# The ring of moving rows in the lag products: row first, or phase first

**Trace summary.** One profiled execution on the slowest core, in us unless ns is written; L12 is line 12 of the kernel. 1 busy time (PEld: TensorE's weight loads), 2 busy tenths in 40 slices (PEclk: granted clock), 3 DMA queues, 4 the chain that ended last, 5 costly groups with the idle time before them and its releaser, 6 DMA issues.

```text
span 1201.4 us, 16038 instructions; the slowest of 8 cores (1197.1 to 1201.4 us)
## 1 busy us (share of the span) xinstructions
PE 1181.8 (98%) x6388; PEld 990.1 (82%) x6388; DVE 978.4 (81%) x1152; ACT 583.0 (49%) x982; POOL 134.2 (11%) x245
## 2 busy tenths in 40 slices
PE   7999999999999999999999999999999999999998
PEld 6888888777777777777777777777799999999998
DVE  3477755699999999999899999998874786777887
ACT  4133333566565656575657666563120344333455
POOL 2011102001010101010101011010200111111100
PEclk9999999999999999999999999999998999999999
DMA  9889985375757576665756575546949878877524
GB/s 237 231 227 246 235 200 180 92 167 154 205 139 184 137 198 146 189 154 161 168 167 160 156 181 146 152 99 140 287 135 246 262 249 252 263 254 242 194 115 161
DMA packets 44170, 225.57 MB, mean 188 GB/s; under 512 B 6940, under 2 KB 8197, under 8 KB 28054
## 3 DMA queue, kind: packets, MB, share of 16 engines
q0 software_dynamic: 20704, 119.95, 39.7%
q1 hardware_dynamic: 23130, 101.53, 28.7%
q10 hardware_dynamic: 262, 3.07, 0.8%
HBM read 147.10 MB, written 77.41 MB: 187 GB/s over the span
## 4 chain that ended last, share of the span: by engine, by line
PE 87%; DVE 9%; ACT 2%; issue 1%; DMA 1%; ACTq 0%; DVEq 0%
PE banks L770 48%; PE banks L1035 15%; PE banks L970 10%; PE banks L786 8%; DVE v_sum_a L1094 4%; DVE v_sum_b L1094 3%; PE banks L755 1%; PE banks L843 1%; DVE x_turned L1080 1%; PE banks L891 1%; PE banks L862 1%; PE banks L822 1%; DMA v_x<-in_lag_t 1%; ACT x_turned L1426 1%; ACT v_last_tap L1492 0%
## 5 line engine op out<-in xcount | busy, mean ns | idle before, releaser
L770 PE MATMUL banks<-x_moving,x_turned 128*128 128x480 f32 x3072 | 756.8, 402 | 0.0
L770 PEld LDWEIGHTS banks<-x_moving,x_turned 128*128 128x128 f32 x3072 | 582.2, 190 | 156.2 <-issue 66.0
L1094 DVE SCALAR_TENSOR_TENSOR v_sum_b<-v_rows_b,v_dw,v_sum_b 96x1024 f32<-96x1024 f32 (+1 forms) x161 | 271.5, 1710 | 16.3 <-ACT v_sum_b L1488 13.7
L1094 DVE SCALAR_TENSOR_TENSOR v_sum_a<-v_rows_a,v_dw,v_sum_a 96x1024 f32<-96x1024 f32 (+2 forms) x168 | 273.0, 1648 | 11.1 <-ACT v_sum_a L1488 7.8
L1608 ACT ACTIVATE y<-banks,bias_all 128x128 f32<-128x128 f32 x384 | 109.3, 367 | 162.2 <-PE banks L1035 162.2
L1426 ACT ACTIVATE x_moving<-x_turned_raw 128x768 fp32r<-128x768 f32 x110 | 87.7, 836 | 119.1 <-PE banks L770 113.6
L1356 DVE TENSOR_TENSOR bands<-constants,spread 128x264 f32<-128x264 f32 x384 | 140.7, 425 | 0.8 <-PE banks L1035 0.2
L786 PE MATMUL banks<-v_x,w_fold 96*96 96x512 f32 x256 | 131.5, 594 | 2.1 <-ACT v_rows_a L1466 2.1
L1080 DVE TENSOR_TENSOR x_turned<-x_turned_raw,x_turned 128x1152 fp32r<-128x1152 f32 x64 | 86.4, 1350 | 52.8 <-ACT x_turned L1426 52.8
L970 PE MATMUL banks<-out_w,v_in 97*128 97x128 f32 x1016 | 124.4, 282 | 0.6 <-DVE x_even L1313 0.6
L970 PEld LDWEIGHTS banks<-out_w,v_in 97*128 97x128 f32 x1016 | 121.0, 198 | 0.8 <-issue 0.7
(11 more groups left out here) (227 smaller groups left out, 661.5 us busy)
## 6 DMA issues: line engine op xcount, KB each, us to landing
x_turned_raw<-in_x_tiles SPq DMA_DIRECT2D x64, 576.0 KB, 7.3
v_x<-in_x POOLq DMA_DIRECT2D x48, 768.0 KB, 10.9
v_in<-v SPq DMA_DIRECT2D x32, 768.0 KB, 6.0
v<-v_last_tap POOLq DMA_DIRECT2D x31, 768.0 KB, 10.9
x_in<-in_x_blocks SPq DMA_DIRECT2D x24, 768.0 KB, 8.3
out<-y POOLq DMA_DIRECT2D x72, 256.0 KB, 5.3
v<-v_sum_a POOLq DMA_DIRECT2D x16, 768.0 KB, 7.4
v<-v_sum_b POOLq DMA_DIRECT2D x16, 768.0 KB, 7.5
```

The costliest lines, as they stand in the source:

```text
L770: ins = nc.tensor.matmul(bank(k)[:, 0:LAGN], xt[:, slot, start:start + 128], xm[:, first:first + 5, p * C:(p + 1) * C], start=(r == 0 and ...
L1094: return nc.vector.scalar_tensor_tensor(made, rows, v_dw[:, t:t + 1], made, ALU.mult, ALU.add)
```

**Old kernel.**

| | us |
|---|---|
| median of 3 runs | 1202.93 |
| lowest and highest run | 1200.61, 1306.14 |
| span of the profiled execution, slowest core | 1201.4 |
| spans of the 8 cores | 1197.1 to 1201.4 |
| TensorE (PE) busy | 1181.8 (98%) |
| weight loads (PEld) busy | 990.1 (82%) |
| VectorE (DVE) busy | 978.4 (81%) |
| ScalarE (ACT) busy | 583.0 (49%) |
| lag products, L770 | 3072 matmuls, the first at 22.5, the last at 828.7 |
| share of L770 in the chain that ended last | 48% |

**Computes.**

```python
x = x + _L0_conv_ref(_gn(x), qkv_w, qkv_dw_w, proj_w)
# _L0_conv_ref: a 1x1 convolution to q, k and v, a depthwise 3x3 over each, then
q = q / jnp.maximum(jnp.linalg.norm(q, axis=-1, keepdims=True), EPS)
k = k / jnp.maximum(jnp.linalg.norm(k, axis=-1, keepdims=True), EPS)
attn = jax.nn.softmax(jnp.einsum('bhcn,bhdn->bhcd', q, k) * scale, axis=-1)
out = jnp.einsum('bhcd,bhdn->bhcn', attn, v)      # 6 heads of 16 channels
# and a 1x1 projection of out
x = x + _L1_conv_ref(_gn(x), ...)                 # depthwise 3x3, its weights made from the pooled image
```

**Patch.** The ring changes from (slot, phase, channel) to (phase, slot, channel). Its size, the slots, the doubled rows and every wait stay. A product moves one run of 480 elements of a partition, where it moved five runs of 96, 768 elements apart. The copy that fills a slot writes eight runs of 96 elements, 960 apart, where it wrote one of 768.

```diff
-M_ROW = PHASES * C
...
-        xm = sb("x_moving", [128, M_RING + 4, M_ROW], f32r, turned_stage)
+        xm = sb("x_moving", [128, PHASES, M_RING + 4, C], f32r, turned_stage)
...
                     ins = nc.tensor.matmul(bank(k)[:, 0:LAGN], xt[:, slot, start:start + 128],
-                                           xm[:, first:first + 5, p * C:(p + 1) * C],
+                                           xm[:, p, first:first + 5, :].rearrange("p s c -> p (s c)"),
                                            start=(r == 0 and p == 0), stop=(r == BH - 1 and p == PHASES - 1))
...
-                inner = raw[:, row % RAW_RING, HALO * C:(HALO + PHASES) * C]
+                inner = raw[:, row % RAW_RING, HALO * C:(HALO + PHASES) * C].rearrange("p (t c) -> p t c", c=C)
                 slot = row % M_RING
                 if slot < 4 and row >= M_RING:
-                    copy(xm[:, slot + M_RING, :], inner)
-                copy(xm[:, slot, :], inner).then_inc(xm_written, 1)
+                    copy(xm[:, :, slot + M_RING, :], inner)
+                copy(xm[:, :, slot, :], inner).then_inc(xm_written, 1)
```

**Outcome.** Over 7 runs of each, the changed kernel took 1197.27 us in the median and the kernel before 1202.33. The ratio leaves out three runs in which the cores of one die ran longer at a lower granted clock (1306.14 us before, 1238.50 and 1314.56 changed), which the medians include. The profiled execution of the changed kernel spans 1195.7 us on its slowest core (the 8 cores 1191.2 to 1195.7), where that of the kernel before spanned 1201.4. The mean granted clock is 0.995 on the slowest core of either, so between these two the clock plays no part.

What follows compares the result with a forecast made beforehand. The prediction took TensorE to bound the lag products at 220 ns each. Its terms summed to about 0, less a few us, giving 1198 us, 8 times in 10 between 1164 and 1206.

Steps and rivals of the forecast that it cites:

- about 0, less a few us: Whole kernel: the summed effect of the new read order, the few us only should a little of the 20 ns lie in the runs.
- a mechanism worth 41 us: Lag products: fp32 neighbours hide what jumps cost; 28 us with V work plus 13 us before it; about four in ten.
- What bounds the stage: Lag products, 3072 matmuls: TensorE is busy throughout and bounds the stage, one product following the other every 220 ns.
- I take the 20 ns as a price of this kind of product: Lag products: the 20 ns above the 200 for 480 columns at 2.4 GHz belong to the product, not its runs.
- Extra runs show no cost there: Band products: four runs of 32 follow at 112 ns, as loads with one run of 128 do, so extra runs are free.
- The strongest way to the other side: Lag products: interval falls toward 203 ns, 17 × 3072 = 52 us, capped, time near 1162 us; about four in ten.
- The cap by VectorE: Part with V work, 620 us: VectorE, busy for 190.9 of 200 us, limits the gain there to 5%, 28 us.
- ScalarE's copies: Copy filling the ring: eight runs of 96 cost nothing on the path; such a tail copy takes 836 ns, the contiguous 837.

**Why the prediction was right, and where it was off.**

The main cause: with one run of 480 elements in place of five of 96, a lag product follows the other after 218.1 ns in place of 220.0. 1.9 ns x 3072 products = 5.8 us in a stage that TensorE bounds; the stage became 5.3 us shorter and the kernel 0.35% faster (ratio 0.9965, 0.9953 to 0.9977). With gaps of 8 elements put between the five rows in the new layout, the products were back at 220.4 ns and the gain was gone (ratio 1.0027).

The forecast was 1198 us and 1197.27 were measured, and that they lie so close is in part luck. The prediction's sum was "about 0, less a few us", from a kernel at 1202.93; nothing in it sized the 5 us between, and a mechanism worth 41 us stood beside it at four in ten.

- **What bounds the stage: right.** The prediction took the time from product to product, 220 ns, as what sets the stage, and the stage followed it in every layout: 798.2 us at 216.9 ns, 800.9 at 218.1, 806.6 at 220.1.
- **"I take the 20 ns as a price of this kind of product", not of its runs: right for most of them.** 18 of the 20 stay with a single run. By the products cut to 288 columns, which follow each other after 132.4 ns, about 14 of the 18 grow with the columns (0.446 ns each in place of 0.417) and about 4 come with each product; this is an estimate from two lengths. Stationary slices of 96 columns instead of 128 made a load 27 ns shorter and the gap 0.7 ns at most, the stage not at all (800.8 us for 800.9), so the length of the weight load doesn't set them. The Trainium skill, page "TensorE: Matmul & The Clock Gate", section "Back-to-back issue gap", gives a warm gap of N / 2.4 + 2.5 ns for a product by itself, by which 480 columns would take 202.5 (an estimate). The products of 480 fp32r columns here don't agree: the least mean gap of any layout was 216.9.
- **"Extra runs show no cost there", carried over from the band products: the step that missed.** The band products of the second layer read four runs of 32 in fp32 and follow each other after 112 ns, as those with one run of 128 do; from that the prediction took the five runs here as free. They were not: 1.9 of the 20 ns went. That was allowed for only as "less a few us", and it is the whole outcome. The groups that the prediction divided, of 7 and 6 loads with lengths to 0.01 us, could not have told 1.9 ns from nothing. The start times of the whole trace before can: over at least 700 gaps of each kind, products with four runs follow each other after 111.7 and 111.9 ns (the two tiles that they read), those with one run after 111.7. So the comparison held for fp32 products, and it did not carry over. The fp32 products take 0.87 ns a column and the lag products 0.45; what is hidden at the one rate need not be at the other. This reason is only argued: the runs show that the layout counts at the faster rate, not why.
- **The strongest way to the other side had its mechanism in small.** It held that the jumps cost 17 ns a product and the time would be near 1162 us. The direction was right, the size nine times too large. And there is no fixed price of each jump: ten runs of 48 gave 220.1 ns, twenty runs of 24 gave 216.9, less than the one run, and 1194.86 us.
- **The cap by VectorE: right in kind, not needed.** The prediction said that VectorE, busy for 190.9 of 200 us, would stop a large gain in the part with V work at 28 us. With 5.8 us to gain VectorE came to 191.7 and stopped nothing. With 288 columns in place of 480, 263 us of product time were taken away and that part became 33 us shorter, VectorE at 198.2 of 200. The part before it, for which the prediction named no cap, gave back 2 to 14 us of some 63 there: the products waited for the copies into the ring, with the DMA engines busy all the time from 60 to 120 us.
- **ScalarE's copies: right.** Written as one run of 768 a copy took 837 ns, as eight of 96 it takes 834, as 32 of 24 it took 835.

What stays open is why these address patterns differ by up to 3.5 ns a product. Neither their number of runs, nor the distance of the runs, nor the levels of steps puts the measured gaps in order. The mean gaps are the same on all 8 cores to 0.01 ns, which speaks against traffic of the moment. Which addresses follow each other, and how they lie to those of the weight loads, is left, and no run here takes it apart.

**What to carry to other kernels.**

Where TensorE bounds a stage, take the time from one matmul to the next from the starts of a long group in the timeline, not from the mean length of one, and multiply what a change does to it by the count: here 1.9 ns gave 5.8 us, the stage became 5.3 us shorter and the kernel 4 to 5 us faster. Take the group long enough for the effect that is looked for: lengths to 0.01 us over six gaps hide 2 ns. Before spending work on the part of such a gap that lies above the columns, cut the columns once and look at the slope and the rest; it parts roughly what grows with the columns from what comes with each product. A neighbour with another element type is weak evidence for what an access pattern costs, and a few layouts tried are better than a rule on runs.

**What the runs showed of the hardware that was not expected.**

- An fp32r product of 480 columns took 216.9 to 220.4 ns from start to start at a granted clock of 1.00, depending on how its moving rows lay in the ring. In each layout the mean early in the stage was the same on all 8 cores to 0.01 ns.
- fp32 products of 128 columns took 111.7 ns with one moving run and 111.7 and 111.9 with four.
- Products that read twenty runs of 24 elements (96 bytes) followed each other faster than with 480 elements in one run: 216.9 against 218.1 ns, ratios to before of 0.9951 (0.9934 to 0.9967) and 0.9965 (0.9953 to 0.9977). The gaps are clear of each other; the intervals of the whole times overlap.
- A weight load that was 27 ns shorter gave back 0.7 ns of the gap at most, and nothing of the stage.
- In the profiled execution of the changed kernel the windows of the lag products show a granted clock of 1.00, and the means over the whole span are 0.995 to 0.998 on the eight cores. The Trainium skill, page "TensorE: Matmul & The Clock Gate", section "Seeing it yourself", tells of a limit at 13/16 of the clock once three cores of a die run dense matmuls. With TensorE busy for 98% on all eight cores, this trace doesn't agree: it has stretches at 2.4 and at 1.2 GHz and none between. The trace of the kernel with 288 columns does: from about 102 us on, six of its eight cores have stretches at 0.81, though TensorE is busy for only 87% on its slowest core. What set the limit off there and not here isn't shown.
